# Head attention: four score banks, and the maxima in three single banks

## The chip, the cores and the metric

The kernel runs on one core of a Trainium2 chip. The metric is the device time of one execution in microseconds, median of three runs: 2761.77 us before (2761.51 to 2764.43).

## The reference

Input x is (8, 1024, 128) in float32. Four sublayers follow one another, each with x = layernorm(x + sublayer(x)): softmax attention with 16 heads of width 8, a gated MLP of ternary weights, a causal attention of one head, and a soft mixture of experts. The change touches only the first, which reads, cut to its core:

```python
Kb, Vb = blocks of 64 keys
def body(carry, kv):
    out, m, l = carry
    K_blk, V_blk = kv
    scores = jnp.einsum('bhqd,bhkd->bhqk', Q, K_blk) * SCALE      # SCALE = 1 / sqrt(8)
    m_new = jnp.maximum(m, scores.max(axis=-1, keepdims=True))
    corr = jnp.exp(m - m_new)
    exp_scores = jnp.exp(scores - m_new)
    chunk_sum = exp_scores.sum(axis=-1, keepdims=True)
    l_new = chunk_sum * corr + chunk_sum
    out_new = out * corr + jnp.einsum('bhqk,bhkd->bhqd', exp_scores, V_blk)
    return (out_new, m_new, l_new), None
# out / l at the end, heads joined, @ out_w.T + out_b
```

l_new doesn't depend on l, so the denominator comes from the last block of 64 keys alone. Its corr needs the maximum over all keys but the last block, beside the maximum over all keys; the numerator is that of a plain softmax.

## The kernel before

All stages run one after the other; `head_attention` (L220 to L566) takes from about 97 us to 1583 us. Each engine has its own instruction list, in a fixed order written out by hand; semaphores join them.

Work is cut into 64 units: 8 batches, 4 groups of 4 heads (G), 2 halves of 512 queries. A unit has 8 steps t, one for each tile of 128 keys, and a step has 4 turns h, one for each head of the group. For a turn, TensorE computes the transposed scores of 128 keys by 512 queries into one bank of PSUM (`score_tile`, L505), ScalarE takes the exponential into `prob` (L472), and one step later TensorE multiplies the values with it (`values`, L517) into `acc`. The query stack carries the negated row maximum in three extra rows, so the score comes out with the maximum already subtracted.

The maxima must be known before a unit starts. They are computed two units ahead from a second set of scores with queries on the partitions (`max_half`, L494): 128 queries by 512 keys for one head. Head pairs use the two halves of TensorE's rows, so a maximum matmul is issued behind each score matmul on the other half of the rows. VectorE reduces them (`max_tile`, L403 for the first 512 keys to one value per head, L406 for the second 512 to eight values per head, one per block of 64), and once a unit reduces `blk_max` to the two maxima (`row_maxima`, L413, L415). GpSimd negates them and splits them into three bfloat16 parts (`negate_max`, L366 to L377), TensorE transposes these (`turn_neg`, L530, after step 4 of the unit before), ScalarE copies them out (`copy_neg`, L458), and SP carries them by DMA through DRAM into the stack's rows (`load_bias`, L302, L306). When a unit's last `values` is done, VectorE copies the accumulator (`copy_acc`, L420, behind the second max tile of the next unit), TensorE transposes it after step 2 (`turn_output`, L525), and ScalarE stores it (`keep_output`, L450). Once per batch SP loads the next batch's values (`v_in`, L328) in unit 6, and GpSimd spreads them (`pad_values`, L350) ahead of negating the maxima.

PSUM has eight banks of 2 KB per partition: a ring of three for scores, `acc`, and two double banks for the maxima. The list `TURNS` gives each score turn, the transposed output ("o"), the transposed maxima ("n") and two blanks of a unit a bank in turn; `wait_bank` makes a turn wait until the last user of its bank has been read. The double bank of max tile s is filled by two matmuls (i = 1, then 0), of which the first waits (`max_taken`) until tile s - 2 has been reduced; the second signals `max_scored`. On TensorE a step is: score, max, score, max, score, max, score, max, then the four value matmuls (two instructions each) of the step before.

Of the kernel before, what the change touches and what calls it, by code (L numbers as in the profile page):

```python
# [5 lines left out]
F32 = mybir.dt.float32  # L6
BF16 = mybir.dt.bfloat16
F32R = mybir.dt.float32r
ALU = mybir.AluOpType
ACT = mybir.ActivationFunctionType  # L10
AX_X = mybir.AxisListType.X

P = 128
# [5 lines left out]
CH = 512  # L19
# [6 lines left out]
G = 4  # L26
NG = H // G
KBLK = 64
# [4 lines left out]
PAIRS = G // 2  # L33
TILE = 64
QK_DMAS = NP * 2
STACK_DMAS = 3 * G
UNITS = 2 * NG
# [4 lines left out]
def wait(eng, sem, value):  # L42

    if not (isinstance(value, int) and value <= 0):
        eng.wait_ge(sem, value)
# [175 lines left out]
def head_attention(nc, ident, ident16, q_scr, k_scr, v_scr, nm_scr, zero_scr, q_st, k_st, stack_loaded,  # L221
# [6 lines left out]
    with ExitStack() as ctx:  # L228
# [6 lines left out]
        QT = CH // P  # L235
# [3 lines left out]
        SLOTS = 1 + CH // KBLK  # L239
        blk_max = sb("blk_max", [P, 2, G * QT, SLOTS], F32)  # L240
# [7 lines left out]
        minus = sb("minus", [P, G * QT], F32)  # L248
        oT = sb("oT", [P, CH], F32)

        psum = [ctx.enter_context(nc.psum_tensor(f"bank{i}", [P, CH], F32)) for i in range(4)]
        max_ps = [ctx.enter_context(nc.psum_tensor(f"max_ps{i}", [P, 2 * CH], F32)) for i in range(2)]
        ring, acc = psum[0:3], psum[3]
        ring16 = [r[:, :].bitcast(BF16) for r in ring]


# [139 lines left out]
        @block.vector  # L396
        def _(dve):
            def max_tile(unit, u, s):
                qt, pair, kh = s // (2 * PAIRS), s // 2 % PAIRS, s % 2
                dve.wait_ge(max_scored, unit * (G * QT) + (s + 1))  # L400
                heads = blk_max[:, u % 2, :, :].rearrange("p (h q) n -> p h q n", q=QT)[:, 2 * pair:2 * pair + 2, qt, :]
                if kh == 0:
                    dve.tensor_reduce(heads[:, :, 0], max_ps[s % 2][:, :].rearrange("p (h k) -> p h k", h=2),  # L403
                                      AX_X, ALU.max).then_inc(max_taken, 1)
                else:
                    dve.tensor_reduce(heads[:, :, 1:SLOTS], max_ps[s % 2][:, :].rearrange("p (h n k) -> p h n k", h=2, k=KBLK),  # L406
                                      AX_X, ALU.max).then_inc(max_taken, 1)

            def row_maxima(unit, u):

                wait(dve, neg_done, unit)
                dve.wait_ge(max_taken, unit * (G * QT) + G * QT)
                dve.tensor_reduce(first_max[:, :], blk_max[:, u % 2, :, 0:SLOTS - 1], AX_X,  # L413
                                  ALU.max).then_inc(max_done, 1)
                dve.tensor_reduce(row_max[:, :], blk_max[:, u % 2, :, :], AX_X, ALU.max).then_inc(max_done, 1)  # L415

            def copy_acc(unit):
                dve.wait_ge(pv_done, unit * NT + NT)
                wait(dve, o_turned, unit)
                dve.tensor_copy(oT[:, :], acc[:, :]).then_inc(acc_copied, 1)  # L420

            for u in range(2):
                for s in range(G * QT):
                    max_tile(u, u, s)
                if u == 0:
                    row_maxima(0, 0)

            def batch(b, first, last):
                for u in range(UNITS):
                    unit = b * UNITS + u  # L430
                    if not (last and u == UNITS - 1):
                        row_maxima(unit + 1, u + 1)
                    for s in range(G * QT):
                        if not (last and u >= UNITS - 2):
                            if s == 0:
                                wait(dve, neg_done, unit + 1)
                            max_tile(unit + 2, u, s)
                        if s == 1 and not (first and u == 0):
                            copy_acc(unit - 1)

            each_batch(dve, batch)
            copy_acc(B * UNITS - 1)

# [37 lines left out]

        @block.tensor
        def _(pe):
            def max_half(b, unit, u, s, i):

                g, half = u % UNITS // 2, u % 2
                qt, pair, kh = s // (2 * PAIRS), s // 2 % PAIRS, s % 2
                if i == 1:
                    if s == 0 and half == 0:
                        pe.wait_ge(stack_loaded[g], b * (STACK_DMAS * 16) + STACK_DMAS * 16)  # L490
                    wait(pe, max_taken, unit * (G * QT) + (s - 1))
                q0 = half * CH + qt * P
                rows = slice(TILE * i, TILE * (i + 1))
                mm = pe.matmul(max_ps[s % 2][:, i * CH:(i + 1) * CH], q_st[g * PAIRS + pair][rows, q0:q0 + P],  # L494
                               k_st[g * PAIRS + pair][rows, kh * CH:(kh + 1) * CH], start=True, stop=True)
                if i == 0:
                    mm.then_inc(max_scored, 1)

            def score_tile(b, u, t, h, last):

                g, half = u // 2, u % 2
                turn = ("s", t * G + h)
                wait_bank(pe, turn, b * UNITS + u, last and u == UNITS - 1)
                rows, pair = slice(TILE * (h % 2), TILE * (h % 2 + 1)), g * PAIRS + h // 2
                pe.matmul(ring[bank_of(turn)][:, :], k_st[pair][rows, t * P:(t + 1) * P],  # L505
                          q_st[pair][rows, half * CH:(half + 1) * CH], start=True, stop=True).then_inc(scored, 1)

            def values(b, unit, u, t):

                g = u % UNITS // 2  # L510
                if t == 0:
                    wait(pe, acc_copied, unit)
                    if u % 2 == 0:
                        pe.wait_ge(v_padded, b * NG + (g + 1))
                pe.wait_ge(exp_done, b * (UNITS * NT * G) + ((u * NT + t) * G + G))
                for h in range(G):
                    mm = pe.matmul(acc[32 * h:32 * h + 32, :], v_pad[g % 2][:, t, h, :], prob[:, t % 2, h, :],  # L517
                                   start=(t == 0), stop=(t == NT - 1))
                mm.then_inc(pv_done, 1)

            def turn_output(unit):
                pe.wait_ge(acc_copied, unit + 1)
                bank = ring[bank_of(("o", 0))]
                for q in range(QT):
                    mm = pe.transpose(bank[:, q * P:(q + 1) * P], oT[:, q * P:(q + 1) * P], ident[:, :])  # L525
                mm.then_inc(o_turned, 1)

            def turn_neg(unit):
                pe.wait_ge(neg_done, unit + 1)
                pe.transpose(ring16[bank_of(("n", 0))][:, 0:P], neg_parts[:, :, :].rearrange("p i n -> p (i n)"),  # L530
                             ident16[:, :]).then_inc(neg_turned, 1)

            for u in range(2):
                for s in range(G * QT):
                    for i in (1, 0):
                        max_half(0, u, u, s, i)
                if u == 0:
                    turn_neg(0)

            def batch(b, first, last):  # L540
                for u in range(UNITS):
                    unit = b * UNITS + u
                    ahead = not (last and u >= UNITS - 2)
                    for t in range(NT):
                        if t == 0:
                            pe.wait_ge(bias_loaded, unit * (G * 16) + G * 16)

                        for h in range(G):
                            score_tile(b, u, t, h, last)
                            if ahead:  # L550
                                max_half(b + (u + 2) // UNITS, unit + 2, u + 2, 2 * t + h // 2, 1 - h % 2)
                        if t > 0:
                            values(b, unit, u, t - 1)
                        elif not (first and u == 0):
                            values(b, unit - 1, u - 1, NT - 1)
                        if t == 2 and not (first and u == 0):
                            wait_bank(pe, ("o", 0), unit, False)
                            turn_output(unit - 1)
                        if t == 4 and not (last and u == UNITS - 1):
                            wait_bank(pe, ("n", 0), unit, False)  # L560
                            turn_neg(unit + 1)

            each_batch(pe, batch)
            values(B - 1, B * UNITS - 1, UNITS - 1, NT - 1)
            pe.wait_ge(exp_done, B * UNITS * NT * G)
            turn_output(B * UNITS - 1)  # L566
# [31 lines left out]
QT = CH // P  # L598
# [1222 lines left out]
```

## Time and profile before

| | |
|---|---|
| median of three runs | 2761.77 us |
| the profiled execution's own time | 2768.21 us |
| its span (first to last instruction) | 2766.4 us |
| TensorE matmul busy, instructions | 2460.0 us (89%), 13064 |
| VectorE | 1830.9 us (66%), 3048 |
| ScalarE | 1533.6 us (55%), 3003 |
| GpSimd | 336.5 us (12%), 727 |
| ScalarE waiting for scores (L472) | 289.6 us |
| VectorE waiting for max_ps (L403) | 175.4 us |

Busy time of the whole span mixes stages. In the page's 40 slices VectorE is at 80 to 90% from the third slice to the 22nd, which is the head attention, and at 20 to 30% behind it. Matmuls are pipelined and their ends are modelled, so a busy TensorE isn't one at its peak. L505 is a line of the kernel; the arrow says what ended the idle time of the engine.

### The profile page before, as it was taken

The numbers are of one execution on the slowest core, as the hardware profiler recorded it, in microseconds if no ns is written. First come the engines' busy times: TensorE is split into PE (matmuls) and PEld (weight loads), VectorE is DVE, ScalarE is ACT, GpSimd is POOL, SyncE is SP. The second block draws the span as 40 slices with busy tenths as digits, with TensorE's granted clock in tenths as the row PEclk, the third lists the DMA queues.
The fourth block names the chain that finished last, engine by engine and source line by source line (L and its number), as shares of the span: only waits on it lengthen the run. The fifth ranks groups of instructions, "written<-read, shape, count | busy, mean of one in ns | idle before, by whom it ended". The sixth has DMA issues, their size and how long they took to land. (4 is left out here: it accounts for less than half of the span.)

```text
span 2766.4 us, 37456 instructions
## 1 busy us (share of the span) xinstructions
PE 2460.0 (89%) x13064; PEld 1204.3 (44%) x13064; DVE 1830.9 (66%) x3048; ACT 1533.6 (55%) x3003; POOL 336.5 (12%) x727
## 2 busy tenths in 40 slices
PE   5699999999999999999999799999999988976776
PEld 3333333333333333333333245455545546664564
DVE  1688888888888888888888232332233237766776
ACT  2177777777777777777777622233223324433553
POOL 6000100000000000000000010110011000003341
PEclk8699999999999999999999989999999989997998
DMA  7711010101010101011100000000000000000001
GB/s 237 231 34 36 25 32 29 34 20 43 19 43 19 35 26 35 27 35 29 32 30 8 10 12 8 8 8 4 8 8 0 0 0 1 0 1 0 16 16 31
DMA packets 47919, 82.38 MB, mean 30 GB/s; under 512 B 7059, under 2 KB 28691, under 8 KB 47766
## 3 DMA queue, kind: packets, MB, share of 16 engines
q1 hardware_dynamic: 41302, 72.58, 8.4%
q10 hardware_dynamic: 6464, 7.81, 0.9%
q8 instruction: 89, 1.46, 0.2%
q14 instruction: 64, 0.52, 0.1%
HBM read 53.62 MB, written 26.75 MB: 29 GB/s over the span
## 5 line engine op out<-in xcount | busy, mean ns | idle before, releaser
L472 ACT ACTIVATE prob<-bank 128x512 f32<-128x512 f32 x2048 | 1057.6, 602 | 289.6 <-PE bank L505 289.6
L505 PE MATMUL bank<-q_stack,k_stack 64*128 64x512 f32 x2048 | 747.4, 448 | 96.3 <-ACT prob L472 93.1
L494 PE MATMUL max_ps<-k_stack,q_stack 64*128 64x512 f32 x2048 | 790.0, 471 | 12.2 <-DVE blk_max L403 6.0
L403 DVE TENSOR_REDUCE blk_max<-max_ps 128x2 f32<-128x1024 f32 x512 | 626.6, 1224 | 175.4 <-PE max_ps L494 175.3
L406 DVE TENSOR_REDUCE blk_max<-max_ps 128x16 f32<-128x1024 f32 x512 | 622.5, 1216 | 0.4
L505 PEld LDWEIGHTS bank<-q_stack,k_stack 64*128 64x128 f32 x2048 | 340.7, 186 | 630.2 <-ACT prob L472 509.5
L517 PE MATMUL bank<-prob,v_pad 128*32 128x512 f32 x4096 | 551.5, 611 | 0.0
L494 PEld LDWEIGHTS max_ps<-k_stack,q_stack 64*128 64x128 f32 x2048 | 337.3, 188 | 69.0 <-DVE blk_max L406 49.2
L758 DVE SCALAR_TENSOR_TENSOR gated<-ring,w_s,silu 128x512 f32<-128x512 f32 x64 | 47.0, 749 | 343.6 <-ACT silu L821 256.8
L810 ACT ACTIVATE hid<-ring,w_g 128x512 f32<-128x512 f32 x128 | 88.0, 687 | 301.9 <-PE ring L887 301.7
L887 PE MATMUL ring<-gated,w_h 128*128 128x512 f32 x512 | 224.9, 592 | 0.0
L887 PE MATMUL ring<-hid,w_h 128*128 128x512 f32 x512 | 224.8, 592 | 0.0
L887 PEld LDWEIGHTS ring<-hid,w_h 128*128 128x128 f32 x512 | 96.1, 190 | 115.3 <-issue 115.3
L887 PEld LDWEIGHTS ring<-gated,w_h 128*128 128x128 f32 x512 | 95.0, 190 | 108.1 <-issue 107.9
L517 PEld LDWEIGHTS bank<-prob,v_pad 128*32 128x32 f32 x4096 | 80.9, 108 | 127.5 <-ACT prob L472 96.1
L871 PE MATMUL ring<-x1T,w_w 128*128 128x512 f32 x256 | 117.7, 604 | 0.7 <-ACT x1T L806 0.7
L350 POOL TENSOR_TENSOR v_pad<-v_in,zeros 128x256 f32<-128x256 f32 x32 | 23.4, 730 | 736.9 <-PE bank L517 507.1
L1021 ACT ACTIVATE pT<-turned 128x512 f32<-128x512 f32 (+2 forms) x96 | 43.6, 489 | 123.8 <-PE turned L1144 123.8
L1154 PE MATMUL outp<-xov,pT 128*128 128x128 f32 x576 | 77.7, 280 | 16.4 <-DVE pre_d L1066 9.0
L821 ACT ACTIVATE silu<-ring,w_s 128x512 f32<-128x512 f32 x64 | 42.4, 686 | 88.6 <-PE ring L871 87.3
L1154 PEld LDWEIGHTS outp<-xov,pT 128*128 128x128 f32 x576 | 71.2, 193 | 31.3 <-issue 20.1
L366 POOL TENSOR_TENSOR m_first<-first_max,zeros 128x16 f32<-128x16 f32 x64 | 14.4, 225 | 567.3 <-DVE row_max L415 567.3
(186 smaller groups left out, 2306.0 us busy)
## 6 DMA issues: line engine op xcount, KB each, us to landing
q_stack<-q_scr SPq DMA_DIRECT2D x128, 128.0 KB
k_stack<-k_scr SPq DMA_DIRECT2D x128, 128.0 KB
q_scr<-o_raw SPq DMA_DIRECT2D x16, 512.0 KB, 6.4
k_scr<-o_raw SPq DMA_DIRECT2D x16, 512.0 KB, 7.0
v_scr<-v_sb SPq DMA_DIRECT2D x8, 512.0 KB, 7.7
v_in<-v_scr SPq DMA_DIRECT2D x8, 512.0 KB, 11.2
q_stack<-nm_scr SPq DMA_DIRECT2D x256, 6.0 KB
x_in<-in_x SPq DMA_DIRECT2D x16, 256.0 KB, 2.9
```

The lines of the kernel that those rows point to most:

```text
L403: dve.tensor_reduce(heads[:, :, 0], max_ps[s % 2][:, :].rearrange("p (h k) -> p h k", h=2), AX_X, ALU.max).then_inc(max_taken, 1)
L406: dve.tensor_reduce(heads[:, :, 1:SLOTS], max_ps[s % 2][:, :].rearrange("p (h n k) -> p h n k", h=2, k=KBLK), AX_X, ALU.max).then_inc(max_ ...
L472: act.activation(prob[:, t % 2, h, :], ring[bank_of(("s", t * G + h))][:, :], ACT.Exp, scale=SCALE0).then_inc(exp_done, 1)
L494: mm = pe.matmul(max_ps[s % 2][:, i * CH:(i + 1) * CH], q_st[g * PAIRS + pair][rows, q0:q0 + P], k_st[g * PAIRS + pair][rows, kh * CH:(kh ...
L505: pe.matmul(ring[bank_of(turn)][:, :], k_st[pair][rows, t * P:(t + 1) * P], q_st[pair][rows, half * CH:(half + 1) * CH], start=True, stop= ...
L517: mm = pe.matmul(acc[32 * h:32 * h + 32, :], v_pad[g % 2][:, t, h, :], prob[:, t % 2, h, :], start=(t == 0), stop=(t == NT - 1))
L758: dve.scalar_tensor_tensor(gated[:, m, :], ring[(2 * m + 1) % 4][:, :], scales["s2"][:, m:m + 1], silu[:, m % 2, :], ALU.mult, ALU.mult).t ...
L810: act.activation(dst[:, m, :], ring[n % 4][:, :], ACT.Gelu, scale=scale[:, m:m + 1]).then_inc(gelu_done, 1)
L871: pe.matmul(ring[(2 * m + o) % 4][:, :], w[:, m * P:(m + 1) * P], x1T[:, :], start=True, stop=True).then_inc(ab_done, 1)
L887: mm = pe.matmul(ring[n % 4][:, :], w[:, k, m * P:(m + 1) * P], src[:, k, :], start=(k == 0), stop=(k == MC - 1))
L1021: act.activation(pT[i % 2][:, p * QT:p * QT + n, :].rearrange("p a b -> p (a b)"), turned[k % 2][:, 0:n * P], ACT.Copy).then_inc(turn_copi ...
L1154: mm = pe.matmul(outp[:, 0:D], pT[i % 2][:, j, :], xov[par][:, j, :], start=(j == 0), stop=(j == i))
```

## The change

`ring` has four banks in place of three, `acc` one as before, and the maxima three single banks in place of two double ones. A max tile is now 512 keys of one head: there are `TILES` = 32 in a unit in place of 16, each with its own wait on `max_taken` (the tile three before has been reduced), one matmul, one signal on `max_scored` and one reduction, to one value or to eight. The matmuls and their order are the same. `copy_acc` stands behind the fourth small tile, where it stood behind the second large one.

```diff
--- before.py
+++ after.py
@@ -248,9 +248,10 @@
         minus = sb("minus", [P, G * QT], F32)
         oT = sb("oT", [P, CH], F32)
 
-        psum = [ctx.enter_context(nc.psum_tensor(f"bank{i}", [P, CH], F32)) for i in range(4)]
-        max_ps = [ctx.enter_context(nc.psum_tensor(f"max_ps{i}", [P, 2 * CH], F32)) for i in range(2)]
-        ring, acc = psum[0:3], psum[3]
+        psum = [ctx.enter_context(nc.psum_tensor(f"bank{i}", [P, CH], F32)) for i in range(5)]
+        max_ps = [ctx.enter_context(nc.psum_tensor(f"max_ps{i}", [P, CH], F32)) for i in range(3)]
+        ring, acc = psum[0:4], psum[4]
+        TILES = 2 * G * QT
         ring16 = [r[:, :].bitcast(BF16) for r in ring]
 
 
@@ -396,20 +397,21 @@
         @block.vector
         def _(dve):
             def max_tile(unit, u, s):
-                qt, pair, kh = s // (2 * PAIRS), s // 2 % PAIRS, s % 2
-                dve.wait_ge(max_scored, unit * (G * QT) + (s + 1))
-                heads = blk_max[:, u % 2, :, :].rearrange("p (h q) n -> p h q n", q=QT)[:, 2 * pair:2 * pair + 2, qt, :]
+                qt, pair, kh, i = s // (4 * PAIRS), s // 4 % PAIRS, s // 2 % 2, 1 - s % 2
+                n = unit * TILES + s
+                dve.wait_ge(max_scored, n + 1)
+                slots = blk_max[:, u % 2, (2 * pair + i) * QT + qt, :]
+                bank = max_ps[n % 3]
                 if kh == 0:
-                    dve.tensor_reduce(heads[:, :, 0], max_ps[s % 2][:, :].rearrange("p (h k) -> p h k", h=2),
+                    dve.tensor_reduce(slots[:, 0:1], bank[:, :], AX_X, ALU.max).then_inc(max_taken, 1)
+                else:
+                    dve.tensor_reduce(slots[:, 1:SLOTS], bank[:, :].rearrange("p (n k) -> p n k", k=KBLK),
                                       AX_X, ALU.max).then_inc(max_taken, 1)
-                else:
-                    dve.tensor_reduce(heads[:, :, 1:SLOTS], max_ps[s % 2][:, :].rearrange("p (h n k) -> p h n k", h=2, k=KBLK),
-                                      AX_X, ALU.max).then_inc(max_taken, 1)
 
             def row_maxima(unit, u):
 
                 wait(dve, neg_done, unit)
-                dve.wait_ge(max_taken, unit * (G * QT) + G * QT)
+                dve.wait_ge(max_taken, unit * TILES + TILES)
                 dve.tensor_reduce(first_max[:, :], blk_max[:, u % 2, :, 0:SLOTS - 1], AX_X,
                                   ALU.max).then_inc(max_done, 1)
                 dve.tensor_reduce(row_max[:, :], blk_max[:, u % 2, :, :], AX_X, ALU.max).then_inc(max_done, 1)
@@ -420,7 +422,7 @@
                 dve.tensor_copy(oT[:, :], acc[:, :]).then_inc(acc_copied, 1)
 
             for u in range(2):
-                for s in range(G * QT):
+                for s in range(TILES):
                     max_tile(u, u, s)
                 if u == 0:
                     row_maxima(0, 0)
@@ -430,12 +432,12 @@
                     unit = b * UNITS + u
                     if not (last and u == UNITS - 1):
                         row_maxima(unit + 1, u + 1)
-                    for s in range(G * QT):
+                    for s in range(TILES):
                         if not (last and u >= UNITS - 2):
                             if s == 0:
                                 wait(dve, neg_done, unit + 1)
                             max_tile(unit + 2, u, s)
-                        if s == 1 and not (first and u == 0):
+                        if s == 3 and not (first and u == 0):
                             copy_acc(unit - 1)
 
             each_batch(dve, batch)
@@ -481,20 +483,19 @@
 
         @block.tensor
         def _(pe):
-            def max_half(b, unit, u, s, i):
+            def max_half(b, unit, u, s):
 
                 g, half = u % UNITS // 2, u % 2
-                qt, pair, kh = s // (2 * PAIRS), s // 2 % PAIRS, s % 2
-                if i == 1:
-                    if s == 0 and half == 0:
-                        pe.wait_ge(stack_loaded[g], b * (STACK_DMAS * 16) + STACK_DMAS * 16)
-                    wait(pe, max_taken, unit * (G * QT) + (s - 1))
+                qt, pair, kh, i = s // (4 * PAIRS), s // 4 % PAIRS, s // 2 % 2, 1 - s % 2
+                n = unit * TILES + s
+                if s == 0 and half == 0:
+                    pe.wait_ge(stack_loaded[g], b * (STACK_DMAS * 16) + STACK_DMAS * 16)
+                wait(pe, max_taken, n - 2)
                 q0 = half * CH + qt * P
                 rows = slice(TILE * i, TILE * (i + 1))
-                mm = pe.matmul(max_ps[s % 2][:, i * CH:(i + 1) * CH], q_st[g * PAIRS + pair][rows, q0:q0 + P],
-                               k_st[g * PAIRS + pair][rows, kh * CH:(kh + 1) * CH], start=True, stop=True)
-                if i == 0:
-                    mm.then_inc(max_scored, 1)
+                pe.matmul(max_ps[n % 3][:, :], q_st[g * PAIRS + pair][rows, q0:q0 + P],
+                          k_st[g * PAIRS + pair][rows, kh * CH:(kh + 1) * CH], start=True,
+                          stop=True).then_inc(max_scored, 1)
 
             def score_tile(b, u, t, h, last):
 
@@ -531,9 +532,8 @@
                              ident16[:, :]).then_inc(neg_turned, 1)
 
             for u in range(2):
-                for s in range(G * QT):
-                    for i in (1, 0):
-                        max_half(0, u, u, s, i)
+                for s in range(TILES):
+                    max_half(0, u, u, s)
                 if u == 0:
                     turn_neg(0)
 
@@ -548,7 +548,7 @@
                         for h in range(G):
                             score_tile(b, u, t, h, last)
                             if ahead:
-                                max_half(b + (u + 2) // UNITS, unit + 2, u + 2, 2 * t + h // 2, 1 - h % 2)
+                                max_half(b + (u + 2) // UNITS, unit + 2, u + 2, G * t + h)
                         if t > 0:
                             values(b, unit, u, t - 1)
                         elif not (first and u == 0):
```

## Rows read from the trace of the kernel before

**Rows 1.** Stretches (core 0: us, busy and count by engine, clock, DMA): a unit, a turn of batches.

```profile
790.72:812.83 22.11, 20.74 (x137) 8.22 (x135) 19.68 (x20) 17.08 (x34) 1.45 (x7) 1.00 0.07 19
271.60:296.90 25.30, 22.01 (x135) 8.51 (x135) 19.67 (x20) 17.10 (x34) 2.14 (x8) 0.93 0.18 52
```

**Rows 2.** Timeline of one ordinary step (start us, us, engine, line, count, idle before).

```profile
807.44 0.49 PE L505 MATMUL bank<-q_stack,k_stack 64*128 64x512 f32 x1
...
807.44 0.72 PE L494 MATMUL max_ps<-k_stack,q_stack 64*128 64x512 f32 x2
...
807.78 0.62 PE L505 MATMUL bank<-q_stack,k_stack 64*128 64x512 f32 x2
...
808.01 0.46 PE L494 MATMUL max_ps<-k_stack,q_stack 64*128 64x512 f32 x1
808.03 2.06 ACT L472 ACTIVATE prob<-bank 128x512 f32<-128x512 f32 x4 [0.60 <-PE bank L505]
808.24 1.23 DVE L403 TENSOR_REDUCE blk_max<-max_ps 128x2 f32<-128x1024 f32 x1 [0.32 <-PE max_ps L494]
...
808.68 0.50 PE L505 MATMUL bank<-q_stack,k_stack 64*128 64x512 f32 x1 [0.21 <-ACT prob L472]
...
809.11 1.07 PE L517 MATMUL bank<-prob,v_pad 128*32 128x512 f32 x8
...
810.10 0.50 PE L505 MATMUL bank<-q_stack,k_stack 64*128 64x512 f32 x1
```

**Rows 3.** Timeline of VectorE from 789.9 us.

```profile
789.94 1.22 DVE L406 TENSOR_REDUCE blk_max<-max_ps 128x16 f32<-128x1024 f32 x1
...
791.67 1.22 DVE L403 TENSOR_REDUCE blk_max<-max_ps 128x2 f32<-128x1024 f32 x1
...
793.94 0.68 DVE L420 COPY oT<-bank 128x512 f32<-128x512 f32 x1
794.53 1.22 DVE L403 TENSOR_REDUCE blk_max<-max_ps 128x2 f32<-128x1024 f32 x1
795.66 1.22 DVE L406 TENSOR_REDUCE blk_max<-max_ps 128x16 f32<-128x1024 f32 x1
```

**Rows 4.** VectorE by form (busy us, mean ns, idle before).

```profile
L403 DVE TENSOR_REDUCE blk_max<-max_ps 128x2 f32<-128x1024 f32 x512 | 626.6, 1224 | 175.4 <-PE max_ps L494 175.3
...
L1379 DVE TENSOR_REDUCE row_top_e<-ring_e 128x2 f32<-128x512 f32 x32 | 22.1, 692 | 30.2 <-PE ring_e L1605 28.8
...
L1041 DVE TENSOR_REDUCE row_top<-score 128x1 f32<-128x512 f32 x8 | 5.5, 691 | 0.3
```

**Rows 5.** Timeline at 796.9 us, TensorE's weight load.

```profile
796.94 0.18 PEld L494 LDWEIGHTS max_ps<-k_stack,q_stack 64*128 64x128 f32 x1 [0.42 <-DVE blk_max L406]
```

**Rows 6.** Timeline of ScalarE, GpSimd and TensorE at a turn of batches.

```profile
263.60 0.27 ACT L458 ACTIVATE negT<-bank 48x128 fp32r<-48x128 bf16 x1 [0.28 <-PE bank L530]
...
285.04 0.73 POOL L350 TENSOR_TENSOR v_pad<-v_in,zeros 128x256 f32<-128x256 f32 x1 [32.92 <-DMA v_in<-v_scr]
...
287.63 0.26 PE L530 MATMUL bank<-ident,neg_parts 128*128 128x128 bf16 x1 [2.13 <-POOL neg_parts L377]
287.83 0.79 PE L505 MATMUL bank<-q_stack,k_stack 64*128 64x512 f32 x1
...
291.49 0.50 PE L505 MATMUL bank<-q_stack,k_stack 64*128 64x512 f32 x1
...
287.93 0.27 ACT L458 ACTIVATE negT<-bank 48x128 fp32r<-48x128 bf16 x1 [2.50 <-PE bank L530]
```

**Rows 7.** Timeline of ScalarE in the last unit.

```profile
1575.28 2.06 ACT L472 ACTIVATE prob<-bank 128x512 f32<-128x512 f32 x4 [0.60 <-PE bank L505]
1577.94 0.60 ACT L472 ACTIVATE prob<-bank 128x512 f32<-128x512 f32 x1 [0.60 <-PE bank L505]
```

**Rows 8.** Timeline of TensorE ahead of the first unit.

```profile
135.36 0.80 PE L494 MATMUL max_ps<-k_stack,q_stack 64*128 64x512 f32 x2 [0.34 <-DVE blk_max L406]
137.92 0.79 PE L505 MATMUL bank<-q_stack,k_stack 64*128 64x512 f32 x1 [1.77 <-DMA q_stack<-nm_scr]
```

## The prediction

> **What bounds the kernel now.** I first read the stretch table for one unit of 22.11 us (32 score tiles, eight steps of four) [rows 1]. TensorE is busy for 20.74 us of it, VectorE 19.68, ScalarE 17.08; the clock is at its upper level, 2.4 GHz (1.00). No engine is full, so a chain through several of them sets the pace, and the timeline of one ordinary step shows which [rows 2]. Call the score matmuls of a step S0 to S3, its maximum matmuls M0 to M3, and the group of value matmuls V. S0 starts at 807.44. Its exponential starts at 808.03, 0.59 later. S3 starts at 808.68, as soon as that exponential ends (0.65): the ring has three banks, so S3 needs the bank of S0 of the same step. V stands behind S3 on TensorE and starts at 809.11 (0.43). The next S0 stands behind V and starts at 810.10 (0.99). The sum is 0.59 + 0.65 + 0.43 + 0.99 = 2.66 us for each step, and the idle notes agree: ScalarE waits 0.60 us for S0, TensorE 0.21 us for the exponential. Eight steps are 21.3; the output's transposes after step 2 and the small transpose after step 4 stand in the same order on TensorE and make up the rest of 22.11.
>
> VectorE isn't in this chain. It idles 0.32 us in an ordinary step [rows 2], and catches up after the extra work that it has once a unit (two small reductions, one copy), as its unbroken run from 789.94 to 795.66 shows [rows 3].
>
> **What the change removes.** With four banks S3 waits for the last exponential of the step before (S3's bank was then read four turns ago). That one starts at 808.03 - 2.66 + 3 x 0.49 = 806.84 and is over at 807.44, when S0 only starts (0.49 is the pitch of exponentials: four take 2.06 in one row [rows 2], with 0.60 for the last). The old chain is gone. TensorE alone would need 0.34 + 0.23 + 0.23 (pairs start at 807.44, 807.78, 808.01 in rows 2, a fourth would follow at the last pitch) + 0.43 + 0.99 = 2.22 us, ScalarE four pitches, 1.95. If nothing else were there, a step would fall from 2.66 to 2.22.
>
> **What is late next.** The maxima now have three banks and four tiles in a step. M3 waits for `max_taken` of the tile three before it, which is M0's tile of the same step. This is the pattern that S3 had. Before, M3 was the second half of a double bank and waited for nothing of its own. The new chain, each link from a row:
> - M0 starts beside S0, right behind V. Its row is 0.49 long; a reduction starts 0.08 after its last matmul ends (the pair of L494 ends at 807.44 + 0.72 = 808.16, L403 starts at 808.24): 0.57 [rows 2].
> - The reduction of 512 keys: nothing of before has this form, but two rows bound it closely. From a PSUM bank of 512 a reduction to two values takes 692 ns, another from PSUM, of 512 scores to one value, 691 [rows 4]. I take 0.69. (Half of the present 1224 ns would be 0.61, the lowest that I allow; 0.75 the highest.)
> - Release to TensorE: L406 starts at 795.66, lasts 1.22 [rows 3], and the weight load that waits for it starts at 796.94 [rows 5]: 0.06.
> - M3 to V: 0.43, as for S3. M3's wait is on its weight load, and V's loads stand behind it. V to the next M0: 0.99.
>
> Sum: 0.57 + 0.69 + 0.06 + 0.43 + 0.99 = 2.74 us, against 2.66. So S3's wait is replaced by M3's, through the engine whose instruction is 0.09 us longer (0.69 against an exponential's 0.60), and a step costs 0.08 more, 0.64 in a unit. The other waits (M0, M1, M2 for tiles 1, 2, 3 of the step before) end 0.2 us or more before they are due, and S0 to S3 find their banks free.
>
> **What VectorE's extra work costs now.** Before, VectorE had two double banks in hand and the extra work was hidden. Now every step's first reduction is in the chain. The pitch of back-to-back reductions is 0.09 below their duration (L403 at 794.53, L406 at 795.66: 1.13 for 1.22 [rows 3]), so 512 keys have a pitch of 0.60; the copy of 512 columns, at 793.94 and followed at 794.53, has 0.59 [rows 3]. VectorE's work in a step is 4 x 0.60 = 2.40, slack 0.34.
> - Row maxima: from the end of L406 (791.16) to the next L403 (791.67) 0.51 us pass [rows 3]. The unit's last tile ends 0.57 + 3 x 0.60 + 0.69 = 3.06 after its step's S0; plus 0.51 is 3.57; the chain wants the next reduction at 2.74 + 0.57 = 3.31. Late by 0.26.
> - The copy of the accumulator, behind the fourth tile: 4 x 0.60 + 0.59 = 2.99 between first reductions in place of 2.74: 0.25.
>
> A unit then takes 0.64 + 0.26 + 0.25 = 1.15 us more, 23.26. For the two extras the bounds are 0 (hidden as before) and 1.10 (their whole 0.51 + 0.59).
>
> **Where this doesn't apply.** 62 of the 64 units carry maxima of a later unit. In seven of them (units 6, 14, ... 54), at the turn of a batch, another chain decides: GpSimd waits for the load of v_in until 285.04, only then negates the maxima of the next unit, and TensorE idles 2.13 us for that [rows 6]. From copy to copy of these maxima 287.93 - 263.60 = 24.33 us pass, by DMAs and GpSimd, which the change leaves alone (SP is released by the copy at 263.60 and issues the same DMAs). 23.26 is less than 24.33, so these intervals stay and 7 x 1.15 isn't paid. TensorE's idle time there shrinks to about 1.0 us. At present the clock is at its lower level, 1.2 GHz, behind it (matmuls of 0.79, one step from 287.83 to 291.49, 3.66 in place of 2.66 [rows 6]; 0.93 on the average of that unit [rows 1]). If the shorter idle time no longer brings that about, 7 x 1.0 is gained. Pauses of 0.2 us keep the clock up and 2.1 us don't; 1.0 lies between, so I take half, -4 (bounds -7 and 0).
>
> The last two units have no maxima and go as slowly as the rest, 2.66 with 0.60 idle on ScalarE [rows 7]. Here the four banks pay: ScalarE needs 1.95, TensorE about 2.0 to 2.2. I take 2.15, so 16 x 0.51 = -8 (bounds 0 and -11).
>
> Ahead of the first unit 64 reductions replace 32, 64 x 0.60 against 32 x 1.13: +2.2 on VectorE, part of it under the bias load, since the first score matmul waits for q_stack's DMA at 137.92, and the last maximum matmul starts at 135.36 [rows 8]. I take +2 (0 to 3). Behind the attention nothing changes.
>
> **Sum.** 55 x 1.15 = +63; +2; -8; -4: +53 us. The profiled execution took 2768.2 (span 2766.4 and 1.8 around it), so 2821 by its own time; the median of the runs is 2761.8, 6.4 below it, so 2815.
>
> The Trainium skill ("Perfetto Trace Analysis", section Optimizing Scalar/DVE Operations) says that where VectorE isn't saturated but makes other engines wait, breaking up its instructions may let work finish sooner; it would speak for a faster kernel, the first rival below. The same section says that grouping helps where the engine is saturated, and puts DVE's overhead at about 125 ns per instruction on PSUM. The trace shows both halves: an instruction's wait falls from 1.22 to 0.69, and VectorE is 19.68 of 22.11 busy. By the 125 ns alone four instructions in place of two cost 0.25 us a step, an estimate from that page, where the pitches of the rows give 2.40 - 2.27 = 0.13.
>
> **Rivals.**
> 1. Faster: M3's wait isn't late, and the pace falls to VectorE's own work, 32 x 0.60 + 0.51 + 0.59 = 20.3 us a unit. 55 x -1.81 = -100, the turns of the batches keep their interval, -8 at the end, +2 ahead: 2656. The place is M3's wait at the end of a step; it decides if M0's tile were freed before S3 is over, 0.8 us after S0. For it: VectorE's total fits. Against: 0.57 + 0.69 + 0.06 = 1.32 is later than 0.8 in every step, as four tiles on three banks always meet. Chance 0.05.
> 2. Nothing gained or lost in a step: the new reduction takes 0.61, the chain is 2.66, the extras hide. Then only the +2, -8 and -4 are left: 2752. Against: rows 4. That the freed bank does nothing for S3 would end here too. Chance 0.07.
> 3. Slower still: the extras count whole, and hand-overs of 32 tiles a unit cost more than I read, 0.64 + 1.10 = 1.74 a unit: 55 x 1.74 = +96, less 10: 2848. For it: VectorE has 0.34 slack a step and no tile in hand. Chance 0.09.
> 4. The clock falls: TensorE pauses 0.5 us a step (2.74 - 2.22) at M3. At 1.2 GHz a step is 3.66 [rows 6], 512 steps x 1.0 = +510: 3270. Against: a step now has 2.66 - 2.22 = 0.44 of pauses at clock 1.00. Chance 0.03. The Trainium skill ("TensorE: Matmul & The Clock Gate", A second HAM failure mode: psum-queue depth-cycling) reports a kernel whose cycling through PSUM banks paused TensorE so often that its clock swung between the levels; rows 1 show no such swing at pauses of this size.
>
> **Numbers.** The forecast has 0.76. Its own range is 55 x (0.75 to 1.5) with the bounds of the small terms, 2790 to 2838. With less than 2 in 10 outside I give 2788 to 2836. A measurement of this kernel can't tell 0.2% (5.5 us) from no change. Faster by more: rival 1 and most of rival 2, 0.10. Within: the rest of rival 2 and a low edge of the forecast, 0.04. Slower: 0.86.
>
> **What would show it.** Right: an ordinary step of 2.74; M3's weight load with an idle note on VectorE's reduction and S3's without one; reductions of 0.69; a step near 3.0 behind the copy; units of 23.2, seven turns of 24.3 between copies; ScalarE idle about 0.7 a step. In the last two units steps near 2.15. Wrong: steps at 2.4 or below (VectorE's pitch decides), a reduction below 0.65, or matmuls of 0.79 in ordinary units.

## The result, and the profile after

The changed kernel takes 2809.1 us (median of four runs, 2806.4 to 2810.7) against 2763.1 for the kernel before on the same chips: slower, ratio 1.016 with a 95% interval of 1.0144 to 1.0176. The forecast was 2815 in a range of 2788 to 2836. The profiled execution took 2810.7 us.

The page of the changed kernel (section 1, and the lines of section 5 that answer to [rows 4] and the table ahead; a line's end says what ended the idle time before it):

```profile
span 2808.9 us, 38480 instructions
...
PE 2523.5 (90%) x13064; PEld 1246.5 (44%) x13064; DVE 1901.4 (68%) x4072; ACT 1533.1 (55%) x3003; POOL 336.6 (12%) x727
...
L474 ACT ACTIVATE prob<-bank 128x512 f32<-128x512 f32 x2048 | 1057.3, 602 | 335.3 <-PE bank L506 334.7
...
L406 DVE TENSOR_REDUCE blk_max<-max_ps 128x1 f32<-128x512 f32 x1024 | 658.9, 685 | 162.1 <-PE max_ps L496 162.1
L408 DVE TENSOR_REDUCE blk_max<-max_ps 128x8 f32<-128x512 f32 x1024 | 655.5, 682 | 0.0
...
L496 PEld LDWEIGHTS max_ps<-k_stack,q_stack 64*128 64x128 f32 x2048 | 346.9, 189 | 326.8 <-DVE blk_max L406 316.1
```

VectorE's 1024 large reductions have become 2048 of 685 and 682 ns. The maximum matmuls' weight loads (L496) wait 316 us in sum for L406, the reduction of the first 512 keys; before, they idled 69 us in all (L494). ScalarE, in 1057.3 us of exponentials as before, now idles 335 us in front of them in place of 290.

One ordinary step of the changed kernel, in the timeline, which answers to [rows 2]:

```profile
834.20 0.50 PE L506 MATMUL bank<-q_stack,k_stack 64*128 64x512 f32 x1
...
834.76 1.29 DVE L406 TENSOR_REDUCE blk_max<-max_ps 128x1 f32<-128x512 f32 x2 [0.25 <-PE max_ps L496]
...
834.79 2.06 ACT L474 ACTIVATE prob<-bank 128x512 f32<-128x512 f32 x4 [0.67 <-PE bank L506]
835.00 0.39 PE L506 MATMUL bank<-q_stack,k_stack 64*128 64x512 f32 x1
...
835.51 0.18 PEld L496 LDWEIGHTS max_ps<-k_stack,q_stack 64*128 64x128 f32 x1 [0.56 <-DVE blk_max L406]
835.51 0.50 PE L496 MATMUL max_ps<-k_stack,q_stack 64*128 64x512 f32 x1
...
835.94 1.07 PE L518 MATMUL bank<-prob,v_pad 128*32 128x512 f32 x8
...
836.94 0.50 PE L506 MATMUL bank<-q_stack,k_stack 64*128 64x512 f32 x1
```

S0 (and M0 beside it) starts at 834.20, the first reduction at 834.76 (0.56), M3's weight load at 835.51 (0.75 later, after 0.56 idle for L406), V at 835.94 (0.43), the next S0 at 836.94 (1.00). The sum is 2.74. S3 starts at 835.00, with the others, and has no idle note: its old wait is gone. The row at 834.79 shows ScalarE idle for 0.67.

VectorE at the start of a unit, behind the row maxima, answers to [rows 3]:

```profile
794.22 1.28 DVE L406 TENSOR_REDUCE blk_max<-max_ps 128x1 f32<-128x512 f32 x2
795.41 1.29 DVE L408 TENSOR_REDUCE blk_max<-max_ps 128x8 f32<-128x512 f32 x2
796.61 0.69 DVE L422 COPY oT<-bank 128x512 f32<-128x512 f32 x1
797.21 1.28 DVE L406 TENSOR_REDUCE blk_max<-max_ps 128x1 f32<-128x512 f32 x2
...
799.93 0.69 DVE L406 TENSOR_REDUCE blk_max<-max_ps 128x1 f32<-128x512 f32 x1 [0.24 <-PE max_ps L496]
```

From the first reduction of step 0 (794.22) to that of step 1 (797.21) 2.99 us pass, four reductions and the copy without a gap; to that of step 2 (799.93) 2.72.

The stretch table (columns as in [rows 1]) for an ordinary unit, the last but one, and two turns of a batch:

```profile
793.69:816.83 23.14, 21.64 (x135) 8.77 (x133) 20.80 (x36) 17.08 (x34) 2.15 (x8) 1.00 0.09 30
1589.40:1606.50 17.10, 17.10 (x103) 5.70 (x99) 1.19 (x3) 16.23 (x34) 1.46 (x7) 1.00 0.01 3
...
275.03:300.89 25.86, 23.00 (x135) 9.28 (x133) 20.78 (x36) 17.09 (x34) 2.15 (x8) 0.93 0.16 48
653.63:677.99 24.36, 21.69 (x135) 8.76 (x133) 20.79 (x36) 17.09 (x34) 2.14 (x8) 1.00 0.16 50
```

The starts of all score matmuls give this ledger of the two profiled executions (42.5 us between their spans). Times are in us; unit 0 is the first, and the seven turns of a batch are units 6, 14, ... 54, each from its first score to the next unit's:

| part | before | after | difference |
|---|---|---|---|
| an ordinary step (median) | 2.67 | 2.73 | +0.06 |
| step 0, step 1 | 2.67, 2.67 | 3.00, 2.99 | +0.32, +0.31 |
| a unit | 22.11 | 23.14 | +1.03 |
| 54 ordinary units | 1195.2 | 1250.1 | +55.0 |
| unit 0 | 22.8 | 24.2 | +1.4 |
| seven turns of a batch | 180.1 | 179.9 | -0.2 |
| last two units, to the last score | 42.6 | 32.8 | -9.8 |
| start of the first score | 137.9 | 134.8 | -3.1 |
| behind the last score | 1187.8 | 1187.0 | -0.8 |

### The profile page after: what moved, and what is told of

It is laid out like the page before. It is cut to its first block and busy times, and to the rows that moved or that the text cites. A ratio compares the mean times of both kernels' runs of the same rounds, so it can differ in the third digit from the quotient of the medians.

```text
span 2808.9 us, 38480 instructions
## 1 busy us (share of the span) xinstructions
PE 2523.5 (90%) x13064; PEld 1246.5 (44%) x13064; DVE 1901.4 (68%) x4072; ACT 1533.1 (55%) x3003; POOL 336.6 (12%) x727
## 3 DMA queue, kind: packets, MB, share of 16 engines
q8 instruction: 89, 1.46, 0.2%
## 5 line engine op out<-in xcount | busy, mean ns | idle before, releaser
L474 ACT ACTIVATE prob<-bank 128x512 f32<-128x512 f32 x2048 | 1057.3, 602 | 335.3 <-PE bank L506 334.7
L496 PE MATMUL max_ps<-k_stack,q_stack 64*128 64x512 f32 x2048 | 763.9, 456 | 94.3 <-DVE blk_max L406 47.8
L406 DVE TENSOR_REDUCE blk_max<-max_ps 128x1 f32<-128x512 f32 x1024 | 658.9, 685 | 162.1 <-PE max_ps L496 162.1
L408 DVE TENSOR_REDUCE blk_max<-max_ps 128x8 f32<-128x512 f32 x1024 | 655.5, 682 | 0.0
L506 PE MATMUL bank<-q_stack,k_stack 64*128 64x512 f32 x2048 | 615.9, 422 | 0.0
L518 PE MATMUL bank<-prob,v_pad 128*32 128x512 f32 x4096 | 550.5, 610 | 0.7 <-ACT prob L474 0.7
L496 PEld LDWEIGHTS max_ps<-k_stack,q_stack 64*128 64x128 f32 x2048 | 346.9, 189 | 326.8 <-DVE blk_max L406 316.1
L518 PEld LDWEIGHTS bank<-prob,v_pad 128*32 128x32 f32 x4096 | 80.8, 108 | 126.0 <-ACT prob L474 93.8
```

The lines of the kernel that those rows point to most:

```text
L406: dve.tensor_reduce(slots[:, 0:1], bank[:, :], AX_X, ALU.max).then_inc(max_taken, 1)
L408: dve.tensor_reduce(slots[:, 1:SLOTS], bank[:, :].rearrange("p (n k) -> p n k", k=KBLK), AX_X, ALU.max).then_inc(max_taken, 1)
L474: act.activation(prob[:, t % 2, h, :], ring[bank_of(("s", t * G + h))][:, :], ACT.Exp, scale=SCALE0).then_inc(exp_done, 1)
L496: pe.matmul(max_ps[n % 3][:, :], q_st[g * PAIRS + pair][rows, q0:q0 + P], k_st[g * PAIRS + pair][rows, kh * CH:(kh + 1) * CH], start=True, ...
```

## The experiments

**Which chain sets the pace.** My theory is the chain M0, its reduction, M3, V, next M0, made by three banks that meet four tiles a step. The rivals are VectorE's total work (four pitches of 0.60 leave it little slack), the fixed part and the signals of 32 small reductions, and the fourth score bank. Four kernels, each the changed one with one edit; the diffs are cut to the lines that matter.

Three score banks again (`e1_ring3_max3`):

```diff
-        ring, acc = psum[0:4], psum[4]
+        ring, acc = psum[0:3], psum[3]
```

> The changed kernel with three score banks again (seven banks in use), maxima in three single banks. Theory (the max banks set the pace: M0, its reduction, M3, V, next M0 = 2.73 us a step): units with maxima stay at 23.14 us, since S3's old wait of 2.66 a step ends earlier than M3's. The last two units, without maxima, go back from 17.1 to 22.1, so the time is 2809 + 10 = 2819. Rival (the fourth score bank takes part in the ordinary units, for better): units longer than 23.3, time above 2825. Rival (the fourth score bank does harm): units shorter, time below 2809.

Measured: 2817.3 us (2815.7 to 2819.8), ratio to the kernel before 1.018. Ordinary units 23.14, the last but one 22.10. In units with maxima the fourth score bank is worth nothing, as S3's chain of 2.66 ends ahead of M3's; it is worth 9.8 us in the two units without maxima (the medians differ by 8.2).

Three score banks and four max banks (`e2_ring3_max4`; the allocations and the bank that the matmul writes change with these lines):

```diff
-        ring, acc = psum[0:4], psum[4]
+        ring, acc = psum[0:3], psum[3]
-                bank = max_ps[n % 3]
+                bank = max_ps[n % 4]
-                wait(pe, max_taken, n - 2)
+                wait(pe, max_taken, n - 3)
```

> Three score banks and four single banks for the maxima, eight in all; every max tile is still 512 keys with a reduction of its own. Theory: with four banks M3 waits for the last tile of the step before, the max chain is gone, S3's chain of the kernel before is back: ordinary steps 2.66 to 2.67, no extra for the copy and the row maxima, units 22.1, time 2763 (2758 to 2770). Rival (it is the 32 small reductions themselves, their fixed part or their signals, that cost): VectorE's work is as in the changed kernel, so units stay near 23.1 and the time near 2815.

Measured: 2765.7 us (2763.8 to 2767.0, ten runs), ratio 1.0004 with an interval of 0.9994 to 1.0014: no difference from the kernel before. Its units are 22.11, steps 0 and 1 2.67 like the others. An ordinary step of it:

```profile
808.32 0.50 PE L506 MATMUL bank<-q_stack,k_stack 64*128 64x512 f32 x1
...
808.89 1.29 DVE L406 TENSOR_REDUCE blk_max<-max_ps 128x1 f32<-128x512 f32 x2 [0.18 <-PE max_ps L496]
...
808.91 2.06 ACT L474 ACTIVATE prob<-bank 128x512 f32<-128x512 f32 x4 [0.60 <-PE bank L506]
...
809.56 0.50 PE L506 MATMUL bank<-q_stack,k_stack 64*128 64x512 f32 x1 [0.28 <-ACT prob L474]
...
809.57 0.50 PE L496 MATMUL max_ps<-k_stack,q_stack 64*128 64x512 f32 x1
...
809.99 1.06 PE L518 MATMUL bank<-prob,v_pad 128*32 128x512 f32 x8
...
810.99 0.50 PE L506 MATMUL bank<-q_stack,k_stack 64*128 64x512 f32 x1
```

S3 waits for the exponential again (0.28) and M3 starts right beside it, with no wait for VectorE. The 2048 small reductions are all there, 685 and 683 ns each. Cutting the maxima into tiles of one head costs nothing by itself in these units; the number of banks that the tiles rotate through does. Only unit 0 pays, 23.86 where it took 22.78 before.

The first max tile of a step, or the last, reduced over half its keys (`e3_short_tile0`, `e4_short_tile3`):

```diff
-                    dve.tensor_reduce(slots[:, 0:1], bank[:, :],
+                    dve.tensor_reduce(slots[:, 0:1], bank[:, 0:CH // 2 if s % 4 == 0 else CH],
```

```diff
+                    keys = KBLK // 2 if s % 4 == 3 else KBLK
-                    dve.tensor_reduce(slots[:, 1:SLOTS], bank[:, :].rearrange("p (n k) -> p n k", k=KBLK),
+                    dve.tensor_reduce(slots[:, 1:SLOTS], bank[:, 0:8 * keys].rearrange("p (n k) -> p n k", k=keys),
```

> The changed kernel, but the first max tile of each step (M0's) is reduced over 256 of its 512 keys, so its reduction is 0.27 us shorter; the other keys are left out. Theory: that reduction is in the chain, an ordinary step falls from 2.73 to 2.47, a unit to about 21.0, the turns of batches keep their 24.3 between copies; time 2809 - 55 x 2.1 = about 2693 (2685 to 2710). Rival (VectorE's total work sets the pace): the same 0.27 a step. The next kernel tells the two apart.

> The changed kernel, but the last max tile of each step (M3's) is reduced over 256 of its 512 keys, as blocks of 32; the other keys are left out. VectorE's work falls by the same 0.27 us a step as with the short first tile. Theory: this tile is outside the chain, ordinary steps stay at 2.73; only the two extras shrink (row maxima from 0.26 to about 0, copy from 0.25 to about 0.15), a unit about 22.8, time about 2789 (2780 to 2795). Rival (VectorE's total work sets the pace): a step falls to 2.47, time near 2693 as with the short first tile.

Measured: 2696.1 us (2693.4 to 2697.3) with the short first tile, 2792.2 us (2788.3 to 2796.3) with the short last one. Both leave half of a tile's keys out of the maxima, so they measure a link and are no faster versions of the kernel. Both take the same time off VectorE (423 and 416 ns in place of 685 and 682). An ordinary step is 2.47 in the first and 2.74 in the second. The timelines, first of the short first tile:

```profile
778.28 0.50 PE L506 MATMUL bank<-q_stack,k_stack 64*128 64x512 f32 x1
...
778.85 1.02 DVE L406 TENSOR_REDUCE blk_max<-max_ps 128x1 f32<-128x256 f32 x2 [0.25 <-PE max_ps L496]
...
779.33 0.18 PEld L496 LDWEIGHTS max_ps<-k_stack,q_stack 64*128 64x128 f32 x1 [0.29 <-DVE blk_max L406]
...
779.76 1.07 PE L518 MATMUL bank<-prob,v_pad 128*32 128x512 f32 x8
...
780.75 0.50 PE L506 MATMUL bank<-q_stack,k_stack 64*128 64x512 f32 x1
```

The reduction starts 0.57 behind M0 and releases M3 0.48 later, where it was 0.75: the whole 0.27 comes out of the step. Then of the short last tile:

```profile
828.09 1.29 DVE L406 TENSOR_REDUCE blk_max<-max_ps 128x1 f32<-128x512 f32 x2 [0.52 <-PE max_ps L497]
...
828.84 0.18 PEld L497 LDWEIGHTS max_ps<-k_stack,q_stack 64*128 64x128 f32 x1 [0.56 <-DVE blk_max L406]
...
829.30 1.01 DVE L409 TENSOR_REDUCE blk_max<-max_ps 128x8 f32<-128x512 f32 x2
```

Here M3 still waits 0.56 for the full first reduction, and the short one stands in the pair behind it, where nothing waits for it; only steps 0 and 1 shorten, from 3.00 and 2.99 to 2.80 and 2.91. This rules out VectorE's total work as the bound of an ordinary step. In those two it is the bound in the changed kernel, where VectorE works without a gap (the rows from 794.22). With the short tile it no longer is in step 1: ahead of the copy of the accumulator VectorE idles for the last V of the unit before (0.08 in the unit that starts at 741.46), and the next reduction is late by that.

**Taking both waits away.** While V stands in one place, a ring of three in a step of four always has one turn that must wait for a bank filled after the last V. So V, not the number of reductions, was to be moved. In steps 2 to 7 the value matmuls are split by columns and stand on either side of the fourth pair (V of key tiles 0 and 7, which open and close the accumulation, stays whole). `values` is told which half of the columns to do; it waits ahead of its first part and signals `pv_done` behind its last:

```diff
                         for h in range(G):
                             score_tile(b, u, t, h, last)
                             if ahead:
                                 max_half(b + (u + 2) // UNITS, unit + 2, u + 2, G * t + h)
-                        if t > 0:
-                            values(b, unit, u, t - 1)
+                            if t >= 2 and h >= 2:
+                                values(b, unit, u, t - 1, (h - 2,))
+                        if t >= 2:
+                            pass
+                        elif t > 0:
+                            values(b, unit, u, t - 1)
```

> The changed kernel, with the value matmuls of steps 2 to 7 split into columns 0 to 255 and 256 to 511; the first part is issued between the third and the fourth pair of score and max matmuls, the second behind the fourth. Theory (any three turns in a row without V between them make a bank come late, and V whole stands in only one place a step): with a part of V on either side of the fourth pair no turn meets an unread bank, and such a step takes what TensorE alone needs, estimated from the durations as 0.34 + 0.23 + 0.43 + 0.54 + 0.43 + 0.54 = 2.5 us. Steps 0 and 1 keep their 3.0 or slightly more. A unit about 22.1, time about 2752 (2735 to 2775). Rival (VectorE's hand-overs set the pace whatever stands where): steps stay at 2.73, and two more switches between matmul shapes make them longer, time above 2809.

> Three score banks, four single max banks, and the value matmuls split in the same way. Theory: S3's wait is passed by the first part of V, so steps 2 to 7 fall from 2.67 to about 2.5 and the copy and the row maxima cost nothing thanks to the fourth max bank; a unit about 21.2 where the kernel before has 22.1, time about 2715 (2700 to 2735), faster than the kernel before and the changed one. Rival (the split costs TensorE as much as the wait did): 2763 or more.

Measured: 2760.8 us (2755.5 to 2764.1, ten runs) for the split on the changed kernel, ratio 0.998 (0.9972 to 0.9991), and 2709.8 us (2707.3 to 2712.0) for the split with three score banks and four max banks, ratio 0.980 (0.9784 to 0.9817). Their units are 22.13 and 21.11. The first was expected 9 us lower. Its units aren't the reason: they take what was expected, 22.1, though step 0 takes 3.26 (3.0 or slightly more was expected). Of the 9 us, 3.0 are in the last two units, where there is no wait of M3 and the split only costs (35.8 us to the last score in place of 32.8), and 5.3 lie between the profiled execution, 2755.5, and the median. The second beats both kernels. A step of it:

```profile
780.32 0.50 PE L506 MATMUL bank<-q_stack,k_stack 64*128 64x512 f32 x1
...
781.24 0.64 PE L520 MATMUL bank<-prob,v_pad 128*32 128x256 f32 x8
...
781.81 0.49 PE L506 MATMUL bank<-q_stack,k_stack 64*128 64x512 f32 x1
...
782.23 0.64 PE L520 MATMUL bank<-prob,v_pad 128*32 128x256 f32 x8
...
782.80 0.49 PE L506 MATMUL bank<-q_stack,k_stack 64*128 64x512 f32 x1
```

A part of V takes from 782.23 to 782.80, 0.57, to the next S0, and the step is 2.48. The matmuls of the fourth turn (781.81) and of the next S0 (782.80) carry no idle note: no bank comes late.

**What holds the turn of a batch.** The forecast left seven units out, by a chain through SP's loads and GpSimd. One edit tests that:

```diff
-                    if u == 6 and not last:
+                    if u == 5 and not last:
                         wait(sp, v_padded, b * NG + NG)
                         sp.dma_start(v_in[:, :, :], v_scr[b + 1, :, :, :]).then_inc(v_loaded, 16)
```

> The changed kernel, with the load of the next batch's values issued one unit earlier (unit 5 in place of 6, ahead of that unit's bias load). Theory (the turn of a batch is set by the chain copy of the maxima, stack loads, v_in, GpSimd, and not by the banks): GpSimd no longer waits there, the seven turns, 25.7 us on average, take 23.14 like the rest, 7 x 2.6 = 18 less: 2791 (2786 to 2797). Rival (something else holds these units, for instance the stack loads themselves): 2809, the waits stay.

> Three score banks, four single max banks, split value matmuls, and the same earlier load. Theory: the seven turns of 26.5 us take 21.1, 7 x 5.4 = 37 less than the 2710 of the kernel without the earlier load: 2672 (2662 to 2682). Rival: 2710.

Measured: 2794.4 us (2792.8 to 2797.8) on the changed kernel; 2673.7 us (2671.7 to 2678.3) on the one with split values and four max banks, ratio 0.9675 (0.9657 to 0.9693) to the kernel before, the fastest of all. All seven turns now take 23.1 and 21.1 us from copy to copy. On the changed kernel GpSimd's row at the turn reads:

```profile
276.81 0.74 POOL L351 TENSOR_TENSOR v_pad<-v_in,zeros 128x256 f32<-128x256 f32 x1 [23.56 <-PE bank L518]
```

It waits for V (L518), which frees its buffer, and no longer for the DMA. A unit of the fastest kernel (columns as in [rows 1]):

```profile
747.00:768.10 21.10, 20.55 (x187) 8.29 (x183) 20.64 (x36) 17.20 (x35) 1.46 (x7) 1.00 0.08 19
```

VectorE is busy for 20.64 of its 21.10 us, TensorE for 20.55.

## Why the prediction was right, point by point

- **The old chain goes, a new one of the same form takes its place.** Right. The links were forecast as 0.57 + 0.69 + 0.06 + 0.43 + 0.99 = 2.74; the timeline above shows 0.56, 0.75 (reduction and release), 0.43 and 1.00, and the median step is 2.73. Four banks for the maxima bring the old chain back, half a reduction takes its half out of the step.
- **The price of a step was a little high.** +0.08 forecast, +0.06 measured: the sums of rounded links gave 2.66 for what is 2.67 and 2.74 for 2.73. Over eight steps that is 0.12 of a unit and over 55 units 7 us.
- **The total is nearer than its terms, by luck.** Against +63, +2, -8 and -4 the ledger has about +56, +1, -9.8 and -0.2. The misses of -7, -1, -2 and +4 partly cancel, and the sum of 47 for 53 is close to the 46.0 between the two medians. The bounds of the terms, added up, give 2785 to 2847, not the 2790 to 2838 that the prediction names as their range; 2809 lies in both.
- **Row maxima and copy, +0.26 and +0.25.** Right: steps 0 and 1 are 0.26 above the ordinary 2.73. With the short last tile, which takes 0.27 from each on VectorE, they gave 0.20 and 0.08, and the second is then held by V, as said above.
- **The turns of a batch stay.** The early load shows that the chain was the one named. The small term in it was mis-sized: I took -4 for a clock that would fall in half of the turns. TensorE's idle time ahead of the transposed maxima was to shrink to about 1.0; it was 1.50, 3.33, 1.16, 0.89, 1.10, 1.35 and 1.46 in the seven turns (2.06 to 2.55 before), and the clock fell in five of them. That the sum came out at 179.9 for 180.1 is luck: six turns were 3.1 us shorter together, and unit 14 was 2.9 longer (28.63, 26.57 from copy to copy in place of 24.62). In that turn the DMA that carries the maxima to DRAM (L303) took 3.1 us in place of 1.4, and SP issued what stands behind it, `v_in` too, 1.75 later. SP's rows, in which L307 waits for that DMA:

```profile
454.78 0.31 SPq L303 DMA_DIRECT2D nm_scr<-negT  x1
457.94 1.18 SPq L307 DMA_DIRECT2D q_stack<-nm_scr  x4
```

The rows of the first turn:

```profile
266.62 0.27 ACT L460 ACTIVATE negT<-bank 48x128 fp32r<-48x128 bf16 x1 [0.34 <-PE bank L531]
...
288.45 0.73 POOL L351 TENSOR_TENSOR v_pad<-v_in,zeros 128x256 f32<-128x256 f32 x1 [34.05 <-DMA v_in<-v_scr]
...
291.06 0.22 PE L531 MATMUL bank<-ident,neg_parts 128*128 128x128 bf16 x1 [1.50 <-POOL neg_parts L378]
291.21 0.49 PE L506 MATMUL bank<-q_stack,k_stack 64*128 64x512 f32 x1
...
292.94 1.94 PE L518 MATMUL bank<-prob,v_pad 128*32 128x512 f32 x8
294.81 0.79 PE L506 MATMUL bank<-q_stack,k_stack 64*128 64x512 f32 x1
...
291.31 0.27 ACT L460 ACTIVATE negT<-bank 48x128 fp32r<-48x128 bf16 x1 [1.90 <-PE bank L531]
```

From copy to copy 24.69 us (266.62 to 291.31), 0.36 more than before (24.33). The step that starts at 291.21 still has matmuls of 0.49; the clock falls only in V of that step, and the next one has 0.79. In the third turn the idle time was 1.16, and the clock stayed at 1.00 (stretch table); in the fifth it was 1.10, and the clock fell (matmuls of 0.79 from 1045.20):

```profile
669.32 0.22 PE L531 MATMUL bank<-ident,neg_parts 128*128 128x128 bf16 x1 [1.16 <-POOL neg_parts L378]
669.46 0.50 PE L506 MATMUL bank<-q_stack,k_stack 64*128 64x512 f32 x1
...
1041.68 0.22 PE L531 MATMUL bank<-ident,neg_parts 128*128 128x128 bf16 x1 [1.10 <-POOL neg_parts L378]
...
1045.20 0.79 PE L506 MATMUL bank<-q_stack,k_stack 64*128 64x512 f32 x1
```

So the length of this pause alone doesn't decide it, and the premise that 1.0 "lies between" a pause that keeps the clock and one that doesn't was too simple. What does decide stays open.

- **The last two units.** Right in kind, mis-sized: -8 forecast, -9.8 measured. The step of 2.15 was well taken: the last unit but one takes 17.09, a mean of 2.14. The 0.51 that a step was to gain was not: it started from the ordinary 2.66, while the mean step of that unit, with its transposes, was 2.76 before (22.09 / 8) and gained 0.62. ScalarE is nearly always busy there, but waits for TensorE now and then. The timeline merges what has less than 0.15 us of idle time between, and this row of 24 exponentials holds two waits of 0.11 for a score:

```profile
1600.66 12.31 ACT L474 ACTIVATE prob<-bank 128x512 f32<-128x512 f32 x24 [0.18 <-PE bank L506]
```

- **Ahead of the first unit.** Mis-sized: I took +2 for twice as many reductions. From the issue of the first `v_in` load to the first score 25.7 us pass before and 26.1 after, and 25.3 to 26.3 over the ten kernels profiled. Unit 0's reductions are hidden by SP: it sends the maxima off only behind its stack loads (they were copied out at 118.91 and sent at 120.33 before, at 116.31 and 116.80 after). Unit 1's are hidden by the bias load that the first score waits for [rows 8]. What is left falls in unit 0, to which the change adds 0.4 more than to another unit (1.4 for 1.03), and 1.1 with four max banks, where another unit gains and loses nothing. The -3.1 in the ledger isn't from the change: the first maximum matmul, ahead of all that the change touches, started at 93.46 in that execution in place of 97.06, and over the ten kernels the first score started between 133.6 and 140.5.
- **The rivals.** Rival 1 needed M0's tile to be freed 0.8 us behind S0; it was freed 1.31 behind it (834.20 to 835.51). Rival 2 needed a reduction of 0.61; it took 0.685. Rival 3 needed the extras whole, 1.10; they were 0.26 each. Rival 4 needed matmuls at 1.2 GHz in ordinary units; the clock there is 1.00.

The section of the Trainium skill that the prediction weighs ("Perfetto Trace Analysis", Optimizing Scalar/DVE Operations) says that breaking up instructions may let work finish sooner where VectorE isn't saturated. The tile was indeed free sooner, 0.75 in place of some 1.28 behind its reduction's start, and the kernel was slower, since the tile that was waited for had become the one just written. The Trainium skill's list for matmuls in "Perfetto Trace Analysis" (Matmul Optimizations) asks that all eight PSUM banks be used. Both kernels, and the one with four max banks, use all eight, and differ by 46 us by how the banks are shared out.

## What to carry to other kernels

With n banks in a ring, ask for each turn what stands on the producer's queue between it and the turn n places earlier. If a long group of other work stands behind the waiting turn and never between the two, consumer, wait and that group form a loop. Here a bank taken from one ring to feed another only moved the loop to the slower consumer. Breaking the long group in two, and placing a part on either side of the waiting turn, paid more (-2.0%, with three score banks and four for the maxima) than any sharing out of banks. A wait hidden at the turn of an outer loop can be read the same way: here one load issued a unit earlier was worth another 1.3%.

## What the runs showed of the hardware that was not expected

- ScalarE's exponentials of 128 x 512 last 0.59 to 0.67 us, and follow one another at 0.48 us on average where nothing holds them (21 of the 23 distances in the row of 24). The 0.51 that the row as a whole gives, (12.31 - 0.60) / 23, comes from the two waits for TensorE inside it, at which the distance is 0.78 and 0.75.
- TensorE's clock need not fall with the pause itself. Behind 2.13 us of idle time the very next score matmul took 0.79 [rows 6], but after 1.50 us of idle time in the first turn it fell some 2 us behind the pause, in the middle of work, and stayed at 1.2 GHz into the next step. Nor does the pause's length tell whether it falls: after 1.10 us in the fifth turn it did, after 1.16 in the third it didn't, and after 1.50 in the sixth turn of `e1_ring3_max3` it didn't either (granted clock 1.00 in that unit).
- A value group of half the columns takes 0.57 us to the next score where the whole takes 0.99: the split costs 0.15 us a step.
